# The second layer norm's variance and inverse deviation, moved from VectorE to GpSimd and done per unit

### Which function is being tuned?

```python
def _layernorm(x, axis=-1, eps=1e-05):
    m = jnp.mean(x, axis=axis, keepdims=True)
    v = jnp.var(x, axis=axis, keepdims=True)
    return (x - m) / jnp.sqrt(v + eps)
...
    x = L0_attn_x                      # (16, 512, 128)
    xn = _layernorm(x, axis=-1)
    s = _L0_attn_ref(xn, ...)          # softmax attention
    g = _silu(_L0_ffn_ref(xn, ...))    # one of 8 experts per token
    x = x + s * g
    xn = _layernorm(x, axis=-1)        # the second norm
    s = _L1_attn_ref(xn, L1_attn_W_qkv)  # linear attention, 16 heads
    g = _silu(_L1_ffn_ref(xn, ...))    # one of 8 experts per token
    x = x + s * g
```

### Which lines change?

GpSimd computes variance and 1/std of the second norm, unit by unit: nine small operations on 8 elements per partition, the last of them a power of -1/2, and then a Newton step and the product with the mean. The integer guess with three Newton steps on VectorE is gone. VectorE's order becomes: statistics of one unit, low half of another, and so on by units. ScalarE's order becomes: normalise a unit, silu of a later one, copy an earlier one's transposes. TensorE's order and the first norm stage stay.

```diff
...
+        neg_half = sb("neg_half", [P, KU], F32)
+            g.memset(neg_half[:], -0.5)
@@ -452,12 +452,53 @@
                                              y_sb[:, s % 4, t, :], None, bounds_check=NT * P - 1,
                                              oob_is_err=False).then_inc(S[f"st{r}"], 16)
 
+            def inv_std_of_second_norm(u):
+
+                S = L[1]
+                step = S["norm_step"]
+                done = 11 * u
+                p = u % 2
+                mine = slice(p * KU, p * KU + KU)
+                of = stats[:, p, :, :]
+                between, within_halves = (mv[:, p, :, i] for i in range(2))
+                total, var, w = (t[:, mine] for t in (nw_a, nw_v, nw_w))
+                y, minus_mean = (t[:, u // 2 % 2, mine] for t in (nw_y, shift))
+                pool.wait_ge(S["stats"], KU * (u + 1))
+                past(pool, S["rstd"], u - 1)
+                g.tensor_tensor(between, of[:, :, 1], of[:, :, 4], ALU.subtract).then_inc(step, 1)
+                g.tensor_tensor(total, of[:, :, 1], of[:, :, 4], ALU.add).then_inc(step, 1)
+                g.tensor_tensor(within_halves, of[:, :, 2], of[:, :, 5], ALU.add).then_inc(S["sums"], 1)
+                pool.wait_ge(step, done + 2)
+                g.tensor_tensor(between, between, between, ALU.mult).then_inc(step, 1)
+                g.tensor_scalar(total, total, -0.5, None, ALU.mult).then_inc(step, 1)
+                pool.wait_ge(S["sums"], u + 1)
+                g.tensor_scalar(within_halves, within_halves, 1.0 / D, LN_EPS, ALU.mult, ALU.add).then_inc(step, 1)
+                pool.wait_ge(step, done + 3)
+                g.tensor_scalar(between, between, 0.25, None, ALU.mult).then_inc(step, 1)
+                pool.wait_ge(step, done + 6)
+                g.tensor_tensor(var, between, within_halves, ALU.add).then_inc(step, 1)
+                past(pool, S["xn"], KU * (u - 3))
+                pool.wait_ge(step, done + 7)
+                g.tensor_tensor(y, var, neg_half[:], ALU.pow).then_inc(step, 1)
+                pool.wait_ge(step, done + 8)
+                g.tensor_tensor(w, y, y, ALU.mult).then_inc(step, 1)
+                pool.wait_ge(step, done + 9)
+                g.tensor_tensor(w, w, var, ALU.mult).then_inc(step, 1)
+                pool.wait_ge(step, done + 10)
+                g.tensor_scalar(w, w, -0.5, 1.5, ALU.mult, ALU.add).then_inc(step, 1)
+                pool.wait_ge(step, done + 11)
+                g.tensor_tensor(y, y, w, ALU.mult).then_inc(S["newton"], 1)
+                pool.wait_ge(S["newton"], u + 1)
+                g.tensor_tensor(minus_mean, total, y, ALU.mult).then_inc(S["rstd"], 1)
+
             for u in range(NU):
                 pool.wait_ge(s_x[u], 16)
             weights_high(0, ew1, ew2)
             slots_of_first_layer()
             scatter(0)
             experts(0)
+            for u in range(NU):
+                inv_std_of_second_norm(u)
             pool.wait_ge(L[1]["added"], NU)
             weights_high(1, fw1, fw2)
             scatter(1)
@@ -497,7 +538,7 @@
 
                 def normalised(u, j, p):
 
-                    act.wait_ge(S["rstd"], j + 1)
+                    act.wait_ge(S["rstd"], u + 1 if l == 1 else j + 1)
                     past(act, S["lo"], u - 1)
                     x = unit(x_sb, u)
                     for k in range(KU):
@@ -515,6 +556,15 @@
                                  ACT.Copy).then_inc(S["xts"], 1)
 
                 def body(j):
+                    if l == 1:
+                        for p in range(2):
+                            if 2 * j + p < NU - 1:
+                                normalised(2 * j + p, j, p)
+                            if within(j + 2, NJ):
+                                silu_of(2 * j + 4 + p)
+                            if within(j - 1, NJ):
+                                to_sbuf(2 * j - 2 + p, p)
+                        return
                     for p in range(2):
 
                         if 2 * j + p < NU - 1:
@@ -525,9 +575,6 @@
                         t_high(0, 0)
                     if l == 0 and j == NJ - 1:
                         v_high(0, 0)
-                    if l == 1 and within(j + 2, NJ):
-                        for p in range(2):
-                            silu_of(2 * j + 4 + p)
                     if within(j - 1, NJ):
                         for p in range(2):
                             to_sbuf(2 * j - 2 + p, p)
@@ -779,6 +826,8 @@
                     else:
                         finished_x(u)
                     x = unit(x_sb, u)
+                    if l == 1:
+                        past(dve, S["sums"], u - 1)
                     for k in range(KU):
                         v.bn_stats(stats[:, u % 2, k, :], x[:, k, :]).then_inc(S["stats"], 1)
 
@@ -811,31 +860,9 @@
                     v.scalar_tensor_tensor(out=shift[:, j % 2, :], in0=nw_a[:], scalar=-0.5, in1=y,
                                            op0=ALU.mult, op1=ALU.mult).then_inc(S["rstd"], 1)
 
-                def rstd_from_bits(j):
-
-                    y, w = nw_y[:, j % 2, :], nw_w[:]
-                    first = (1 + 3 * NEWTON) * j
-                    past(dve, S["xn"], 2 * KU * (j - 1))
-                    dve.wait_ge(S["norm_step"], NORM_STEPS * (j + 1))
-
-                    v.tensor_scalar(y.bitcast(I32), nw_v[:].bitcast(I32), -0.5, float(RSQRT_SEED + 7 * 2 ** 22),
-                                    ALU.mult, ALU.add).then_inc(S["newton"], 1)
-                    for i in range(NEWTON):
-                        dve.wait_ge(S["newton"], first + 3 * i + 1)
-                        v.tensor_tensor(w, y, y, ALU.mult).then_inc(S["newton"], 1)
-                        dve.wait_ge(S["newton"], first + 3 * i + 2)
-                        v.scalar_tensor_tensor(out=w, in0=w, scalar=-0.5 / D, in1=nw_v[:], op0=ALU.mult, op1=ALU.mult
-                                               ).then_inc(S["newton"], 1)
-                        dve.wait_ge(S["newton"], first + 3 * i + 3)
-                        v.scalar_tensor_tensor(out=y, in0=w, scalar=1.5, in1=y, op0=ALU.add, op1=ALU.mult
-                                               ).then_inc(S["newton"], 1)
-                    dve.wait_ge(S["newton"], first + 3 * NEWTON + 1)
-                    v.scalar_tensor_tensor(out=shift[:, j % 2, :], in0=nw_a[:], scalar=-0.5, in1=y,
-                                           op0=ALU.mult, op1=ALU.mult).then_inc(S["rstd"], 1)
-
                 def normalised(u):
 
-                    dve.wait_ge(S["rstd"], NJ)
+                    dve.wait_ge(S["rstd"], NU if l == 1 else NJ)
                     dve.wait_ge(S["lo"], u - 1)
                     j = u // 2
                     for k in range(KU):
@@ -859,14 +886,18 @@
                     if within(j - 2, NJ):
                         for p in range(2):
                             keep_logits(2 * j - 4 + p, p)
+                    if j == NJ - 1:
+                        normalised(NU - 1)
+                    if l == 1:
+                        for p in range(2):
+                            if within(j + 1, NJ):
+                                statistics(2 * j + 2 + p)
+                            halves(2 * j + p, p)
+                        return
                     if within(j + 1, NJ):
                         for p in range(2):
                             statistics(2 * j + 2 + p)
                         variance(j + 1)
-                        if l == 1:
-                            rstd_from_bits(j + 1)
-                    if j == NJ - 1:
-                        normalised(NU - 1)
                     halves(2 * j, 0)
                     if l == 0 and within(j + 1, NJ):
                         rstd(j + 1)
@@ -881,8 +912,9 @@
 
                 for u in range(2):
                     statistics(u)
-                variance(0)
-                (rstd, rstd_from_bits)[l](0)
+                if l == 0:
+                    variance(0)
+                    rstd(0)
                 for j in range(NJ):
                     body(j)
                 if l == 1:
```

More of the change, by code:

```diff
@@ L13 @@
 U32 = mybir.dt.uint32
-RSQRT_SEED = 0x5F3759DF
 def past(engine, sem, value):
@@ L188, in build @@
         NORM_STEPS = 5
-        NEWTON = 3
         BESIDE = 3
@@ L200, in build @@
                  "pt_lo", "pv", "att"],
-                ["silu", "times_att", "added", "under_top", "gate_e", "delta"]]
+                ["silu", "times_att", "added", "sums", "under_top", "gate_e", "delta"]]
         L = [{n: sem(f"{n}_{l}") for n in NAMES + ONLY[l]} for l in range(2)]
```

### Where does the old version spend its time?

The page is one execution under the profiler, slowest core; times in us unless marked ns, Lnnn a source line. Parts: engine busy times, 40 slices in busy tenths (PEclk is TensorE's granted clock), DMA queues, the critical chain, the costliest instruction groups (busy, mean ns, idle before and its releaser), DMA issues.

```text
span 680.9 us, 18417 instructions
## 1 busy us (share of the span) xinstructions
PE 497.0 (73%) x5427; PEld 408.2 (60%) x5428; DVE 527.2 (77%) x1238; ACT 505.8 (74%) x1146; POOL 336.4 (49%) x346
## 2 busy tenths in 40 slices
PE   1267999999989999998004364676776999999900
PEld 0255777777778888887004342454555898889800
DVE  4987879999967767676499868889987776667738
ACT  2886888888887777776269854989987776767637
POOL 2600008777744767677100603777730376767720
PEclk9977999999999999999556665999988999999955
DMA  7999000333324434342610911232324134433257
GB/s 251 326 263 227 2 2 25 97 108 108 93 53 80 89 78 89 78 86 48 239 69 1 110 17 35 83 96 81 97 60 60 37 76 89 90 80 83 61 196 299
DMA packets 109950, 69.13 MB, mean 102 GB/s; under 512 B 79195, under 2 KB 93601, under 8 KB 109889
## 3 DMA queue, kind: packets, MB, share of 16 engines
q1 hardware_dynamic: 90048, 47.28, 27.3%
q0 software_dynamic: 19840, 21.07, 13.0%
HBM read 30.93 MB, written 33.18 MB: 94 GB/s over the span
## 4 chain that ended last, share of the span: by engine, by line
PE 44%; DVE 25%; ACT 15%; issue 9%; DMA 2%; POOL 1%; DVEq 1%; SPq 1%; ACTq 1%; POOLq 0%
PE bank L1232 13%; PE bank L1231 13%; PE bank L1233 11%; ACT slots L514 3%; PE bank L1328 3%; ACT tv L505 3%; ACT pt L670 3%; DVE ss L1083 2%; DVE stats L783 2%; DVE h L1168 2%; ACT h L678 2%; POOL experts_y L451 1%; DVE w L1204 1%; DVE x_sb L1211 1%; DMA w<-experts_y 1%
## 5 line engine op out<-in xcount | busy, mean ns | idle before, releaser
L451 POOL DMA_INDIRECT experts_y<-prob,ids x156 | 171.5, 1100 | 108.2 <-DVE prob L1174 62.9
L440 POOL DMA_INDIRECT sorted_rows<-xn,pos x128 | 131.9, 1030 | 68.6 <-issue 38.4
L670 ACT ACTIVATE pt<-bank,b 128x256 f32<-128x256 f32 x312 | 122.9, 475 | 57.2 <-PE bank L1233 37.0
L1231 PE MATMUL bank<-w,h 128*128 x624 | 121.4, 218 | 5.4 <-DVE h L1168 4.0
L1232 PE MATMUL bank<-w,h 128*128 x624 | 118.6, 218 | 0.1
L1233 PE MATMUL bank<-w,h 128*128 x624 | 118.6, 218 | 0.0
L1231 PE MATMUL bank<-xgt,w 128*128 128x256 f16 x312 | 85.1, 273 | 4.8 <-DVE h L1166 3.6
L1233 PE MATMUL bank<-xgt,w 128*128 128x256 f16 x312 | 85.0, 273 | 0.0
L1232 PE MATMUL bank<-xgt,w 128*128 128x256 f16 x312 | 85.0, 273 | 0.0
L1164 DVE CAST h<-pt 128x512 f16<-128x512 f32 x78 | 35.2, 451 | 48.8 <-ACT pt L670 48.8
L1231 PEld LDWEIGHTS bank<-w,h 128*128 128x128 f16 x624 | 60.3, 97 | 15.7 <-issue 12.5
(11 more groups left out here) (210 smaller groups left out, 1445.2 us busy)
## 6 DMA issues: line engine op xcount, KB each, us to landing
sorted_rows<-slots SPq DMA_DIRECT2D x2, 5031.0 KB, 35.8
w<-experts_y SPq DMA_DIRECT2D x16, 512.0 KB, 7.4
x_sb<-in_L_attn_x SPq DMA_DIRECT2D x8, 512.0 KB, 6.9
h<-in_L_ffn_w SPq DMA_DIRECT2D x16, 256.0 KB
h<-in_L_ffn_W SPq DMA_DIRECT2D x16, 256.0 KB, 3.1
out<-x_sb SPq DMA_DIRECT2D x16, 256.0 KB, 2.8
experts_y<-prob,ids POOLq DMA_INDIRECT x156
w<-in_L_ffn_w POOLq DMA_DIRECT2D x16, 128.0 KB, 26.7
```

Source lines behind the costliest of these rows:

```text
L440: g.indirect_dma_start(rows_d[l][:, :], bass.IndirectOffsetOnAxis(pos[:, t:t + 1], 0), xn16[:, t, :], None).then_inc(L[l][f"scat{t % 4}"], 16)
L451: g.indirect_dma_start(y_d[l][:, :], bass.IndirectOffsetOnAxis(ids[:, r, t:t + 1], 0), y_sb[:, s % 4, t, :], None, bounds_check=NT * P - 1 ...
L670: a.activation(h32[:, g, c * TS:c * TS + TS], bank[:, 2 + 2 * (r % 2) + g, c * TS:c * TS + TS], ACT.Gelu if l == 0 else ACT.Relu, bias=b1[ ...
L1231: pe.matmul(out, left(0), right(0), start=start, stop=False)
```

### How long did it take before?

| | us |
|---|---|
| median of 3 runs (679.49 to 683.6) | 681.78 |
| the profiled execution | 682.64 |
| its span in the profile | 680.9 |
| busy PE / DVE / ACT / POOL over the span | 497.0 / 527.2 / 505.8 / 336.4 |
| second norm stage, first VectorE work to last copy by ScalarE | 333.07 to 398.5 |

### What happened to the run time?

Slower: a run takes 1.6% more time than it did.

The changed kernel takes 692.54 us, the median of 4 runs (689.53 to 698.59), against 681.53 us for the kernel before in runs beside it. The ratio is 1.0162 with a 95% interval of 1.0124 to 1.02. So it is about 1.6% slower, 11.0 us by the medians. The profiled execution took 691.86 us and its span is 690.1 us.

The account below looks back on a forecast made before the run. The prediction took ScalarE to limit the second norm stage. An earlier start (3.6 us) plus two vanished waits (4.0) less new short waits (1.2) gave 6.4 us off 681.8: 675.4 us, range 672 to 680.

Parts of the forecast that it names:

- ScalarE limits this stage: Second norm stage, kernel before: ScalarE is the limiting engine, working 47.25 of 54.1 us, with the chain of waits running through it.
- GpSimd's chain of 14 operations takes 3.5 us: Start of the second norm stage: unit 0's variance and 1/std on GpSimd let ScalarE start 3.6 us sooner, near 340.8.
- GpSimd's chain hides behind ScalarE's seven microseconds: Second norm stage, each unit: GpSimd's added work is covered by ScalarE's seven microseconds per unit.
- new short waits: Second norm stage: an allowance of 1.2 us taken off the expected gain.
- ScalarE's waits of 2.03 and 1.98 us for VectorE's low half: Second norm stage: both should go with only one unit's statistics between halves, a gain of 4.0 us.
- ScalarE's 2.62 us of waiting for the last transposes stay: Second norm stage: this 2.62 us wait remains, since TensorE's order is unchanged.
- Nothing later depends on more than the stage's end: After the second norm stage: the whole 6.4 us gain is on the path and reaches the kernel's end.
- The way to a slower kernel: Second norm stage: one unit's GpSimd chain takes about 9 us, ScalarE waits two per unit, near 697 us; chance of slower 0.06.

### Why was the prediction wrong?

The kernel became 11.0 us slower (692.54 us against 681.53) because the chain of small operations behind each unit (8 tiles of 128 tokens) was moved to GpSimd, where it takes 7.17 us on average and up to 9.93 us. ScalarE, the limiting engine before, takes 6.9 us for its fullest units and waits where the chain is longer than its own turn. GpSimd then issues the next layer's weight loads 16 us late. Two parts of similar size make the loss: the norm stage ends 5.3 us later, and VectorE waits 5.2 us more for weights. With VectorE's wait for the weights moved behind work that does not need them, the changed kernel took 687.33 us. With the Newton step (four of GpSimd's 14 operations) left out as well it took 679.36 us, 3.4 us less than the kernel before in the runs beside it. Moving that wait in the kernel before changed nothing (ratio 0.9991, 0.9964 to 1.0018).

Point by point:

- **ScalarE limits this stage.** Right for the kernel before: it works 47.3 of 54.1 us there. In the changed kernel GpSimd took that place, busy 51.25 of the 57.32 us of its eight chains, which follow one another without a pause.
- **GpSimd's chain of 14 operations takes 3.5 us, 4.3 at most, so ScalarE starts at 340.8 us.** This step failed first. The chain takes 4.99 us when nothing disturbs it, and 7.61 us in the first unit, so ScalarE started at 344.99. The bound took the power for an ordinary operation; it takes 1.67 us where the others take 0.20. The rest is VectorE: in the first unit three operations were stretched from 0.20 to between 0.95 and 1.19 us, each ending with a VectorE operation that reads two tensors from SBUF. With VectorE's product and sum replaced by reductions of the same duration, which read one, the first chain took 4.98 us, and from ScalarE's first silu to its last copy the stage took 62.2 us instead of 71.9, even less than the 66.6 us of the kernel before.
- **GpSimd's chain hides behind ScalarE's seven microseconds.** This step cost most in the stage. The chains took 4.99 to 9.93 us, and ScalarE waited 1.54, 3.37 and 3.72 us for them, 8.63 us where the prediction took off 1.2 for new short waits. Without the Newton step, with ten operations instead of fourteen, these waits were 1.96 us in all and the stage was 7.9 us shorter.
- **ScalarE's waits of 2.03 and 1.98 us for VectorE's low half (the 16-bit rest of the normalised unit) go, because it no longer stands behind two units' statistics.** They went, but the reason was incomplete. With the new order of VectorE and ScalarE alone, and the chain still on VectorE, ScalarE waited 2.34 and 1.92 us at the same places, now for the pair's 1/std, and the kernel took 681.67 us (ratio 0.9986, 0.9968 to 1.0004). The order by itself gives nothing.
- **ScalarE's 2.62 us of waiting for the last transposes stay.** Right, to the hundredth.
- **Nothing later depends on more than the stage's end.** Wrong, and half of the loss. GpSimd issues the weight loads behind its chains, at 394.69 us instead of 378.49, and VectorE stood idle for 5.23 us before the second half of the routing choice, which waits for all sixteen loads. The trace of before showed GpSimd going straight from the last finished x to these loads; what it would hold up was not asked.
- **The way to a slower kernel: power and waits behind VectorE make the chain about 9 us, 697 us.** This was what happened in the stage, in a milder form: 7.17 us on average, up to 9.93, and behind the first unit a wait of ScalarE at three units only. The weight loads, 5.2 of the 11.0 us, were no part of it. Its chance was given as 0.06 on the strength of one row of an undisturbed GpSimd operation and none of a power.

The Trainium skill, "SBUF — State Buffer", section "SBUF: two separate sides", says that VectorE and GpSimd share one pair of ports to SBUF as an exclusive lock, and that a VectorE operation with two SBUF inputs blocks a GpSimd operation that reads SBUF until it is done. The trace agrees: all 17 small operations of GpSimd that took over 0.9 us instead of 0.20 end within 0.08 us behind such an operation, and with two of its three kinds (product and sum, not the low half) replaced by reductions 6 were left. The same section says that the one that starts first, GpSimd's too, holds the pair for its whole instruction. That did not come out here: a power from 341.12 to 342.81 us did not hold back VectorE's product from 341.30 to 342.51, which took its usual 1.21 us, and for a GpSimd operation in flight the measurement decides. In the kernel without the Newton step there were four more such cases, with powers starting at 340.14, 351.26, 369.18 and 378.90 us and VectorE operations of 1.21 to 1.22 us.

### What carries over to other kernels?

Before a chain of small operations is moved to GpSimd, price it beside VectorE as VectorE will be then: beside VectorE with three two-input operations of 1.2 us for each unit, 14 operations that take 5.0 us undisturbed took 7.2 us on average and up to 9.9. Compare that with the pace of the limiting engine, not with the idle time of GpSimd. Then look at what GpSimd does next in its queue, here weight loads, and who waits for it with one coarse wait for everything; move that wait to its first use. In the changed kernel that gave 5.2 us, in the kernel before nothing.

### What did the runs show of the hardware that was not expected?

- GpSimd's tensor-tensor power on 8 elements per partition took 1.67 us, eight times the 0.20 us of a product or a sum of the same shape; dependent small operations followed each other every 0.28 us, independent ones every 0.17.
- GpSimd's small operations were held to the end of the two-input VectorE operation, at times of two back to back: one that began at 379.31 us took 2.40 us, through the low half (379.30 to 380.51) and the next unit's product (380.43 to 381.66). Others got through between two: one from 349.36 to 350.58 us ended with the low half (349.30 to 350.53), though the product had begun at 350.44. VectorE's sum took at most 1.28 us, against 1.23 in the kernel before.
- The statistics (bn_stats) and reductions of one input held nothing back: with the product and the sum replaced by reductions, the first unit's small operations took 0.19 to 0.26 us.
